# Graph network, second layer's edges: the query rows' transfers issued first in each turn

## The chip, the cores and the metric

One Trainium2 chip, one of its cores. The time is device microseconds of one launch; lower is better. Each kernel's time is the median of its runs. One further execution was recorded with the hardware profiler, and every row shown below comes from that one.

## What is computed

The reference is a stack of two graph layers and two feed-forward layers over 6250 nodes of 256 values, with 100000 edges sorted by their target node. The change touches the second graph layer (`_L1_gnn_ref`), an attention over edges with 4 heads of 32 values:

```python
kj = k[src] + e
alpha = jnp.einsum('ehc,ehc->eh', q[dst], kj) * scale
amax = jax.ops.segment_max(alpha, dst, num_segments=n)
expa = jnp.exp(alpha - amax[dst])
asum = jax.ops.segment_sum(expa, dst, num_segments=n)
alpha = expa / (asum[dst] + 1e-16)
msg = (v[src] + e) * alpha[..., None]
out = jax.ops.segment_sum(msg, dst, num_segments=n)
```

`e` is a projection of 64 edge features to 128 values, `k`, `v` and `q` are node projections of 128 values each. Since the edges are sorted by target, a segment is a run of neighbouring edges.

## The kernel before

The program is one stage after another: first graph layer, first feed-forward layer, second graph layer, second feed-forward layer. All engines meet at a barrier between stages, so what one stage loses or gains is not hidden by another. The stage at issue is `attend_edges`.

The edges are laid out as 128 partitions of 782 columns, so that one partition holds 782 consecutive edges. The 782 columns are cut into T = 46 tiles of BC = 17 columns. Everything is unrolled; no loop counter is left at run time. For each tile t:

- GpSimd gathers key and value rows (1 KB for each edge) from a table in DRAM into `kv[t % 3]`, one indirect DMA for each column, so 17 for a tile (L1573). There are three buffers; ahead of its three parts (columns 0 to 5, 6 to 11, 12 to 16) it waits for `freed`, which VectorE raises in `sum_up(t - 3)`.
- TensorE transposes the edge features (`ea[t % 2]`, L1587) and projects them (L1599) into five PSUM banks, ScalarE copies the transposed features between the two (L1616). PSUM bank g of tile t+1 is written when VectorE has read that bank of tile t.
- VectorE runs `score(t)`: it adds the projection to keys and values (L1682, five instructions), multiplies the keys by the queries (L1685), reduces them to 4 scores an edge (L1686), and forms the running maxima with two scans (L1692, L1693). The last instruction is L1699.
- ScalarE runs `weigh(t)` (exponentials, from L1628 on) and `scale(t)`, 68 short instructions that multiply the values by their weights (L1645), and between these the five copies of features for tile t+2.
- VectorE runs `sum_up(t)`: first L1714 and L1717 (the carried sum), then for each of 17 columns one running sum (L1723 or L1726), and beside each one instruction L1671 of `carry_query(t + 2, k)`, which spreads a target's query row over the edges of its run, in place in `qd`. So the query rows of tile t+2 must be in SBUF when `sum_up(t)` begins.

VectorE's order is `score(0)`, and then for each t `score(t + 1)`, `sum_up(t)`. What is called turn t below is the time from the start of one `sum_up` (L1714) to the start of the next.

The rows of the queries (`qd[t % 2]`, 1088 KB for a tile), the edge features (`ea[t % 2]`, 544 KB) and the stores of the sums (`ob[t % 2]`, 1156 KB) all go through SyncE's one instruction stream. It runs strictly in the written order: a wait in it holds all transfers written behind it. Its waits are: `load_edges(t)` for `ea_used` at least t-1 (TensorE has transposed the whole of tile t-2), `load_queries(t)` for `q_used` at least t-1, and the store of tile t for `done`, at the end of `sum_up(t)`. VectorE raises `q_used` to 1 after it has spread the queries of tiles 0 and 1, and then once in each `sum_up(t)` at its second column, when the other query buffer's last column has been read for the last time.

Of the kernel before, what the change touches and what calls it, by code (L numbers as in the profile page):

```python
# [123 lines left out]
def flat(t, w):  # L124

    return t[:].rearrange("p a b -> p (a b)")
# [1367 lines left out]
def attend_edges(nc, g, s, wedge, keep, reset, qfirst, kvtable, sums, last):  # L1494
# [6 lines left out]
    T = C // BC  # L1501
# [30 lines left out]
    def cols(t):  # L1532
        return slice(t * BC, (t + 1) * BC)

    with s.block() as block:
        @block.sync
        def _(sp):
            def load_edges(t):
                if t >= 2:
                    sp.wait_ge(ea_used, t - 1)  # L1540
                sp.dma_start(ea[t % 2][:], rows[:, cols(t), :]).then_inc(ea_got[t % 2], 16)

            def load_queries(t):
                if t >= 2:
                    sp.wait_ge(q_used, t - 1)
                sp.dma_start(qd[t % 2][:], qrows[:, cols(t), :]).then_inc(q_got[t % 2], 16)

            for t in range(2):
                load_edges(t)
            for t in range(2):  # L1550
                load_queries(t)
            for t in range(2, 4):
                load_edges(t)
            for t in range(T):
                if t + 4 < T:
                    load_edges(t + 4)
                if t + 2 < T:
                    load_queries(t + 2)
                sp.wait_ge(done, t + 1)
                sp.wait_ge(peaked, t + 1)  # L1560
                sp.dma_start(out[:, cols(t), :], ob[t % 2][:]).then_inc(stored[t % 2], 16)
            for h in range(2):
                sp.wait_ge(stored[h], 16 * (T // 2))
# [101 lines left out]
        def _(v):  # L1665
            ln = Links(v, dve)

            def carry_query(t, k):
                before = qd[t % 2][:, k - 1, :] if k else qd[1 - t % 2][:, BC - 1, :]
                col = t * BC + k  # L1670
                return v.scalar_tensor_tensor(out=qd[t % 2][:, k, :], in0=before, scalar=keep[:, col:col + 1],  # L1671
                                              in1=qd[t % 2][:, k, :], op0=ALU.mult, op1=ALU.add)

            def score(t):
                h = t % 2
                keys = kv[t % KV][:, :, 0:MSG]
                v.wait_ge(got[t % KV], 16 * BC * (t // KV + 1))
                for gi, cs in enumerate(groups):
                    part = kv[t % KV][:, cs[0]:cs[0] + len(cs), 0:2 * MSG].rearrange("p c (z m) -> p c z m", z=2)
                    e = pe_[gi][:, 0:len(cs) * P].rearrange("p (c o m) -> p c o m", o=1, m=P).to_broadcast([P, len(cs), 2, P])  # L1680
                    v.wait_ge(e_ready, t * NG + gi + 1)
                    v.tensor_tensor(part, part, e, ALU.add).then_inc(e_read, 1)  # L1682
                v.wait_ge(e_read, (t + 1) * NG)
                ln.settle()
                ln.link(v.tensor_tensor(keys, qd[h][:], keys, ALU.mult))  # L1685
                ln.mark(v.tensor_reduce(sc[:, :, 1:].rearrange("p h c -> p c h"),  # L1686
                                        keys.rearrange("p c (h d) -> p c h d", h=HEADS), AX.X, ALU.add))
                ln.link(v.tensor_copy(sc[:, :, 0:1], mb[1 - h][:, :, BC:B1]))
                v.wait_ge(mapped, 2 * (t + 1))
                if t >= 2:  # L1690
                    v.wait_ge(peaked, t - 1)
                ln.link(v.tensor_tensor_scan(flat(mb[h], HB), flat(fresh[h], HB), flat(sc, HB), 0.0, ALU.add, ALU.max))  # L1692
                ln.link(v.tensor_tensor_scan(flat(top, HB)[:, ::-1], flat(until[h], HB)[:, ::-1], flat(mb[h], HB)[:, ::-1], 0.0,  # L1693
                                             ALU.add, ALU.max))
                if t >= 2:
                    v.wait_ge(weighed, t - 1)
                    v.wait_ge(done, t - 1)
                ln.mark(v.tensor_tensor(wd[h][:, :, 1:], sc[:, :, 1:], top[:, :, 1:], ALU.subtract))
                v.scalar_tensor_tensor(out=wd[h][:, :, 0:1], in0=mb[h][:, :, 0:1], scalar=reset[:, t * BC:t * BC + 1],  # L1699
                                       in1=top[:, :, 1:2], op0=ALU.add, op1=ALU.subtract).then_inc(scored, 1)  # L1700
# [56 lines left out]
                ln.link(carry_query(0, k))  # L1757
            for k in range(BC):
                ln.link(carry_query(1, k))
            v.sem_inc(q_used, 1)  # L1760
            score(0)
            for t in range(T):
                if t + 1 < T:
                    score(t + 1)
# [711 lines left out]
```

## Time and profile before

| | before |
|---|---|
| median of 3 runs | 5634.76 us (5630.25 to 5640.84) |
| profiled execution, its own time | 5637.05 us |
| its span, first to last instruction | 5635.0 us |
| VectorE busy | 3144.0 us (56%) |
| GpSimd busy | 3039.4 us (54%) |
| TensorE matmul busy | 2181.8 us (39%) |
| ScalarE busy | 1697.0 us (30%) |
| indirect gathers L1573 | 782, 875.5 us busy, 353.2 us idle before them |

The busy shares are averages over stages with different limits. The stage at issue runs from about 2213 us to about 3460 us of the span. In the profile a row of the timeline names an instruction by its line, with its output and inputs by the program's names; a bracket at a row's end is the idle time of its engine just before it and what ended that. "issue" is time in which the engine waited for nothing that the profile shows. `SPq` rows are SyncE's DMA issues; their duration is that of the issue, not of the transfer.

### The profile page before, as it was taken

Reading aid. Unit: us, or ns where it says so; the run is one execution under the profiler, and the core shown is the slowest. Engines: PE = TensorE matmul, PEld = TensorE weight load, DVE = VectorE, ACT = ScalarE, POOL = GpSimd, SP = SyncE. Lnnn points to the kernel's source line nnn. Section 1 sums busy time; section 2 is a strip of 40 time slices with the busy share of each in tenths; the row PEclk is TensorE's granted clock in tenths of the full one; section 3 lists DMA queues with packets and bytes.
Section 4 is the critical chain, followed back from the end, with each engine's and each line's share of the span. In section 5 each row is a group of like instructions: output and inputs, shape, how many; then the busy total and the mean of one; then the engine's idle time right before and its main releaser. Section 6 shows DMA issues by size and latency. Waiting matters only on the chain. (4 is left out here: it accounts for less than half of the span.)

```text
span 5635.0 us, 48325 instructions
## 1 busy us (share of the span) xinstructions
PE 2181.8 (39%) x8512; PEld 1628.3 (29%) x8512; DVE 3144.0 (56%) x9492; ACT 1697.0 (30%) x5507; POOL 3039.4 (54%) x3013
## 2 busy tenths in 40 slices
PE   0400000003319987455445542310456665556400
PEld 0300000002217754333333331110445544445300
DVE  4466777777892246777777777685322222222217
ACT  1133333331003311666666664102122212222100
POOL 3477777775000005777777774203377777777750
PEclk9755555556659998555555555655578887878755
DMA  2478888884008004555555552000312222222215
GB/s 79 98 271 304 300 291 299 302 304 135 23 5 364 0 20 141 179 194 189 193 183 194 187 194 100 21 0 27 69 30 40 43 40 38 40 38 40 35 49 195
DMA packets 248261, 740.58 MB, mean 131 GB/s; under 512 B 85474, under 2 KB 140556, under 8 KB 218412
## 3 DMA queue, kind: packets, MB, share of 16 engines
q1 hardware_dynamic: 111596, 487.98, 23.5%
q0 software_dynamic: 121760, 237.55, 16.0%
q10 hardware_dynamic: 14752, 13.51, 0.8%
q14 instruction: 119, 0.97, 0.1%
q8 instruction: 34, 0.56, 0.0%
HBM read 459.94 MB, written 278.91 MB: 131 GB/s over the span
## 5 line engine op out<-in xcount | busy, mean ns | idle before, releaser
L1971 POOL DMA_INDIRECT x1l_ge<-rtable,x1e_src x1024 | 978.7, 956 | 333.2 <-issue 311.4
L1573 POOL DMA_INDIRECT g1e_kv<-kvtable,g_src x782 | 875.5, 1120 | 353.2 <-issue 225.4
L950 POOL DMA_INDIRECT g0e_zg<-ztable,g_src x782 | 771.7, 987 | 265.8 <-issue 243.4
L1645 ACT ACTIVATE g1e_kv<-g1e_kv 128x32 f32<-128x32 f32 x3128 | 689.7, 314 | 0.0
L1599 PE MATMUL g1e_pe<-g_wedge,g1e_eat 64*128 64x128 f32 x1564 | 415.0, 440 | 604.4 <-DVE g1e_kv L1682 582.6
L1599 PEld LDWEIGHTS g1e_pe<-g_wedge,g1e_eat 64*128 64x128 f32 x1564 | 350.3, 324 | 688.8 <-issue 680.4
L761 PE MATMUL car_pr<-car_diag,g_ones 128*128 128x128 f32 x24 | 9.5, 501 | 1234.5 <-DVE car_diag L716 1234.5
L2106 PE MATMUL x1l_ph<-x1l_xt,x1r_w 128*128 128x320 f32 x1280 | 382.8, 459 | 230.6 <-ACT x1l_ht L2150 230.0
L997 DVE SCALAR_TENSOR_TENSOR g0e_ob<-g0e_ob,g0e_wd,g0e_zg 128x256 f32<-128x256 f32 x782 | 381.4, 488 | 71.0 <-ACT g0e_zg L1020 12.4
L2116 PE MATMUL x1l_py<-x1r_w,x1l_ht 128*128 128x256 f32 x1600 | 368.8, 392 | 25.6 <-DVE x1l_yb L2022 25.6
L618 POOL DMA_INDIRECT qfirst<-g1p_q,qs_ai x50 | 49.1, 982 | 603.9 <-DVE qkv_out L1797 603.9
L761 PEld LDWEIGHTS car_pr<-car_diag,g_ones 128*128 128x128 f32 x24 | 6.0, 310 | 1238.2 <-DVE car_diag L716 1238.2
L2106 PEld LDWEIGHTS x1l_ph<-x1l_xt,x1r_w 128*128 128x128 f32 x1280 | 257.8, 203 | 347.7 <-ACT x1l_ht L2150 240.2
L2022 DVE TENSOR_TENSOR x1l_yb<-x1l_py,x1r_b 128x256 f32<-128x256 f32 x200 | 84.7, 424 | 472.9 <-PE x1l_py L2116 472.8
L2116 PEld LDWEIGHTS x1l_py<-x1r_w,x1l_ht 128*128 128x128 f32 x1600 | 316.4, 198 | 74.6 <-DVE x1l_yb L2022 26.0
L1020 ACT ACTIVATE g0e_zg<-g0e_zg,g0e_wd 128x256 f32<-128x256 f32 x782 | 316.9, 494 | 3.5
L970 DVE CUSTOM_DVE_ANT_0 g0e_ea<-g0e_ea,g0e_wew 128x256 f32<-128x256 f32 x782 | 275.7, 417 | 8.9 <-DMA g0e_ea<-in_edge_attr 7.3
L1671 DVE SCALAR_TENSOR_TENSOR g1e_qd<-g1e_qd,g1e_keep 128x128 f32<-128x128 f32 x781 | 268.6, 344 | 13.0 <-DMA g1e_qd<-qfirst 11.8
L555 POOL DMA_INDIRECT seg_rows<-keys,seg_gi x100 | 94.6, 946 | 327.7 <-DVE seg_gi L531 297.9
L2029 DVE TENSOR_TENSOR x1l_sc<-x1l_ge,x1e_adst 128x128 f32<-128x128 f32 x32 | 12.3, 384 | 461.3 <-DMA x1l_ge<-rtable,x1e_src 461.3
L1726 DVE SCALAR_TENSOR_TENSOR g1e_ob<-g1e_ob,g1e_keep,g1e_kv 128x132 f32<-128x132 f32 x736 | 256.1, 348 | 2.5 <-ACT g1e_kv L1645 0.8
L1616 ACT ACTIVATE g1e_eat<-g1e_pt 64x512 f32<-64x512 f32 (+1 forms) x230 | 119.3, 519 | 433.2 <-PE g1e_pt L1587 433.1
(431 smaller groups left out, 4953.1 us busy)
## 6 DMA issues: line engine op xcount, KB each, us to landing
gat_sums<-g0e_ob SPq DMA_DIRECT2D x46, 2193.0 KB, 8.3
g0e_ea<-in_edge_attr SPq DMA_DIRECT2D x46, 2176.0 KB, 13.9
msg_sums<-g1e_ob SPq DMA_DIRECT2D x46, 1156.0 KB, 4.5
qfirst<-f_zero SPq DMA_DIRECT2D x46, 1088.0 KB, 27.0
g1e_qd<-qfirst SPq DMA_DIRECT2D x46, 1088.0 KB, 7.2
expert_outputs<-x1l_yb SPq DMA_DIRECT2D x40, 640.0 KB, 3.0
x1g_y<-expert_outputs SPq DMA_DIRECT2D x10, 2560.0 KB, 9.6
g1e_ea<-in_edge_attr SPq DMA_DIRECT2D x46, 544.0 KB, 4.0
```

The lines of the kernel that those rows point to most:

```text
L950: pool.indirect_dma_start(zg[h][:, k, :], None, ztable, bass.IndirectOffsetOnAxis(ap=g.src[:, col:col + 1], axis=0)).then_inc(z_got[h], 16)
L970: ins = v.tensor_tensor_reduce(ea[h][:, k, :], ea[h][:, k, :], wew[:], 1.0, 0.0, ALU.mult, ALU.add, ew[:, k:k + 1])
L997: ins = v.scalar_tensor_tensor(out=ob[h][:, k, 0:D], in0=before[:, 0:D], scalar=wd[h][:, 0, k:k + 1], in1=zg[h][:, k, 0:D], op0=ALU.mult, ...
L1020: act.activation(zg[h][:, k, 0:D], zg[h][:, k, 0:D], ACT.Copy, scale=wd[h][:, 1, k:k + 1]).then_inc(scaled[h], 1)
L1573: pool.indirect_dma_start(kv[t % KV][:, k, 0:2 * MSG], None, kvtable, bass.IndirectOffsetOnAxis(ap=g.src[:, col:col + 1], axis=0)).then_in ...
L1599: ins = pe.matmul(pe_[gi][:, z * P:(z + 1) * P], eat[n % 2][:, z * P:(z + 1) * P], wedge[:], start=True, stop=True)
L1645: ins = act.activation(vv, vv, ACT.Copy, scale=kv[t % KV][:, k, 2 * MSG + a:2 * MSG + a + 1])
L1671: return v.scalar_tensor_tensor(out=qd[t % 2][:, k, :], in0=before, scalar=keep[:, col:col + 1], in1=qd[t % 2][:, k, :], op0=ALU.mult, op1 ...
L1726: ins = v.scalar_tensor_tensor(out=to, in0=before, scalar=keep[:, col:col + 1], in1=add, op0=ALU.mult, op1=ALU.add)
L1971: pool.indirect_dma_start(ge[k][:, c, :], None, table, bass.IndirectOffsetOnAxis(ap=src[:, col:col + 1], axis=0)).then_inc(got[k], 16)
L2106: ins = pe.matmul(ph[u % 4][:, 0:hw], w1[:, k, ch * P:(ch + 1) * P], xt[:, k, z * hw:(z + 1) * hw], start=(k == 0), stop=(k == 1))
L2116: ins = pe.matmul(py[n % 2][:, 0:D], ht[q % 2][:, c, j * P:(j + 1) * P], w2[:, q * HC + c, :], start=(c == 0), stop=(c == HC - 1))
```

## The change

In SyncE's stream the query transfer of a turn is that of tile t+3 instead of t+2, and it stands first, ahead of the edge features of tile t+4 and of the store of tile t. The query transfer of tile 2 stands ahead of the loop. Before, `q_used` rose ahead of `score(0)`, and now behind it. The meaning of its count stays: it is 1 when buffer 0 may be overwritten by tile 2, and `sum_up(t)` makes it t+2, the value for which `load_queries(t + 3)` waits.

```diff
@@ -1551,11 +1551,12 @@
                 load_queries(t)
             for t in range(2, 4):
                 load_edges(t)
+            load_queries(2)
             for t in range(T):
+                if t + 3 < T:
+                    load_queries(t + 3)
                 if t + 4 < T:
                     load_edges(t + 4)
-                if t + 2 < T:
-                    load_queries(t + 2)
                 sp.wait_ge(done, t + 1)
                 sp.wait_ge(peaked, t + 1)
                 sp.dma_start(out[:, cols(t), :], ob[t % 2][:]).then_inc(stored[t % 2], 16)
@@ -1757,8 +1758,8 @@
                 ln.link(carry_query(0, k))
             for k in range(BC):
                 ln.link(carry_query(1, k))
+            score(0)
             v.sem_inc(q_used, 1)
-            score(0)
             for t in range(T):
                 if t + 1 < T:
                     score(t + 1)
```

SyncE's stream of this stage before, from the first query transfers on (`g1e_qd` are query rows, `g1e_ea` edge features, `msg_sums` the stored sums):

```order
 L1546 DMA g1e_qd<-qfirst 128x2176 x2
 L1541 DMA g1e_ea<-in_edge_attr 128x1088 x3
 L1546 DMA g1e_qd<-qfirst 128x2176
 L1561 DMA msg_sums<-g1e_ob 128x2312
 L1541 DMA g1e_ea<-in_edge_attr 128x1088
 L1546 DMA g1e_qd<-qfirst 128x2176
 L1561 DMA msg_sums<-g1e_ob 128x2312
```

Edges 2, 3 and 4 stand ahead of query transfer 2, and each later query transfer (t+2) stands behind edges t+4. The same place now:

```order
 L1546 DMA g1e_qd<-qfirst 128x2176 x2
 L1541 DMA g1e_ea<-in_edge_attr 128x1088 x2
 L1546 DMA g1e_qd<-qfirst 128x2176 x2
 L1541 DMA g1e_ea<-in_edge_attr 128x1088
 L1562 DMA msg_sums<-g1e_ob 128x2312
 L1546 DMA g1e_qd<-qfirst 128x2176
 L1541 DMA g1e_ea<-in_edge_attr 128x1088
 L1562 DMA msg_sums<-g1e_ob 128x2312
```

Query transfers 2 and 3 now stand together ahead of edges 4, and each turn reads queries t+3, edges t+4, store t. The number of transfers is the same. No instruction of VectorE, ScalarE, TensorE or GpSimd has moved; only VectorE's first raise of `q_used` has.

## Rows read from the trace of the kernel before

**Rows 1.** Waits from 2303 to 3381 us: us in total, times, longest.
```profile
DVE g1e_dc L1714 <- DMA g1e_qd<-qfirst: 265.4, 41, 7.7
...
POOL g1e_kv L1573 <- DVEq L1745: 118.5, 40, 4.4
```

**Rows 2.** Timeline of turn 12: start us, us, engine, line.
```profile
2599.87 0.29 DVE L1714 TENSOR_TENSOR g1e_dc<-g1e_ob,g1e_wd 128x128 f32<-128x128 f32 x1 [7.52 <-DMA g1e_qd<-qfirst]
...
2609.06 0.33 SPq L1561 DMA_DIRECT2D msg_sums<-g1e_ob  x1
...
2609.25 4.94 DVE L1682 TENSOR_TENSOR g1e_kv<-g1e_kv,g1e_pe 128x1024 f32<-128x1024 f32 x5
...
2614.23 2.43 DVE L1685 TENSOR_TENSOR g1e_kv<-g1e_qd,g1e_kv 128x2176 f32<-128x2176 f32 x1
...
2619.12 0.33 SPq L1541 DMA_DIRECT2D g1e_ea<-in_edge_attr  x1
...
2619.49 0.43 SPq L1546 DMA_DIRECT2D g1e_qd<-qfirst  x1
...
2619.89 3.49 ACT L1645 ACTIVATE g1e_kv<-g1e_kv 128x32 f32<-128x32 f32 x16
...
2623.28 0.20 ACT L1628 ACTIVATE g1e_wd<-g1e_wd 128x4 f32<-128x4 f32 x1
...
2626.55 0.31 DVE L1714 TENSOR_TENSOR g1e_dc<-g1e_ob,g1e_wd 128x128 f32<-128x128 f32 x1 [6.24 <-DMA g1e_qd<-qfirst]
```

**Rows 3.** Query transfers, us from issue to landing.
```profile
DMA to landing us min/median/max: 6.7/7.2/11.0
```

**Rows 4.** Timeline of GpSimd in the same turn.
```profile
2603.54 1.02 POOL L1573 DMA_INDIRECT g1e_kv<-kvtable,g_src  x1 [4.04 <-DVEq L1745]
...
2604.86 2.60 POOL L1573 DMA_INDIRECT g1e_kv<-kvtable,g_src  x1 [0.30 <-issue]
...
2615.42 2.05 POOL L1573 DMA_INDIRECT g1e_kv<-kvtable,g_src  x1 [0.30 <-issue]
```

**Rows 5.** Gathers from 2303.2 to 3380.6 us grouped: count, busy, mean ns, idle before.
```profile
L1573 POOL DMA_INDIRECT g1e_kv<-kvtable,g_src x681 | 764.8, 1123 | 313.7 <-issue 195.3 <-DVEq L1745 118.5
```

**Rows 6.** The same, 2214 to 2227.8 us.
```profile
L1573 POOL DMA_INDIRECT g1e_kv<-kvtable,g_src x11 | 10.4, 945 | 3.4 <-issue 3.4
```

**Rows 7.** The same, 3423.5 to 3432.9 us.
```profile
L1573 POOL DMA_INDIRECT g1e_kv<-kvtable,g_src x6 | 7.5, 1250 | 1.8 <-issue 1.8
```

**Rows 8.** The same, 3409.8 to 3435.3 us.
```profile
L1573 POOL DMA_INDIRECT g1e_kv<-kvtable,g_src x17 | 20.5, 1206 | 5.2 <-issue 5.2
```

**Rows 9.** The same, 2846.7 to 2856 us.
```profile
L1573 POOL DMA_INDIRECT g1e_kv<-kvtable,g_src x7 | 7.2, 1028 | 2.1 <-issue 2.1
```

**Rows 10.** Landing of the gathers issued at 2609.10, 2610.42 and 2611.67 us.
```profile
DMA to landing us min/median/max: 4.8/4.8/4.8
...
DMA to landing us min/median/max: 4.2/4.2/4.2
...
DMA to landing us min/median/max: 3.4/3.4/3.4
```

**Rows 11.** Timeline: last gather of tile 1, VectorE in turns 0 and 41.
```profile
2256.22 0.95 POOL L1573 DMA_INDIRECT g1e_kv<-kvtable,g_src  x1 [0.30 <-issue]
...
2276.56 0.29 DVE L1714 TENSOR_TENSOR g1e_dc<-g1e_ob,g1e_wd 128x128 f32<-128x128 f32 x1 [6.45 <-DMA g1e_qd<-qfirst]
...
3380.70 0.29 DVE L1714 TENSOR_TENSOR g1e_dc<-g1e_ob,g1e_wd 128x128 f32<-128x128 f32 x1 [6.41 <-DMA g1e_qd<-qfirst]
```

**Rows 12.** Timeline of the last turns, VectorE and GpSimd.
```profile
3401.14 0.29 DVE L1714 TENSOR_TENSOR g1e_dc<-g1e_ob,g1e_wd 128x128 f32<-128x128 f32 x1
...
3416.72 2.94 POOL L1573 DMA_INDIRECT g1e_kv<-kvtable,g_src  x1 [0.30 <-issue]
...
3434.30 0.94 POOL L1573 DMA_INDIRECT g1e_kv<-kvtable,g_src  x1 [0.30 <-issue]
...
3437.73 4.94 DVE L1682 TENSOR_TENSOR g1e_kv<-g1e_kv,g1e_pe 128x1024 f32<-128x1024 f32 x5 [5.80 <-DMA g1e_kv<-kvtable,g_src]
```

## The prediction

> **What bounds the kernel now.** I read the page first (which engines are busy, and which stage the changed lines belong to), then the waits of that stage alone, then one turn of it instruction by instruction, then GpSimd's row of gathers, and last the few turns at the stage's end, which differ from the others.
>
> The waits of turns 1 to 41 show VectorE idle ahead of L1714 for 265.4 us in 41 waits, 6.5 us each, until a query transfer lands, and GpSimd idle for 118.5 us in 40 waits, 3.0 us each, until VectorE gives a gather buffer back [rows 1]. The reader is to see two engines, each of which waits for something, so neither is full. Turn 12 shows how the two hang together [rows 2]. VectorE works from 2599.87 to 2609.25 (sum_up, 9.38 us) and then on score; its idle time of 6.24 us ahead of 2626.55 began at 2620.31, so score took 11.06 us. Its work is 20.44 us, the turn 26.68 us. The query transfer it waits for was issued at 2619.49, directly behind the edge transfer at 2619.12, and that one waited for TensorE to finish transposing. The transfer needs 7.2 us (6.7 at least) [rows 3]: 2619.49 + 7.1 = 2626.6. The buffer had been free since the second column of the sum_up that began at 2599.87, some 18 us earlier. So the chain of a turn is: features transposed, edge issue, query issue, landing, sum_up. GpSimd's wait is behind it: its gather at 2603.54 could start only when that sum_up had freed the first part [rows 4].
>
> **What the change does to that chain.** The turn averages (3380.70 - 2276.56)/41 = 26.93 us over turns 0 to 40 [rows 11]. Now the transfer for tile t+3 is issued at the second column of sum_up(t), about 1.2 us into it, and is needed at the start of sum_up(t+1), at least 20.44 - 1.2 = 19.2 us later. Against a landing of 7.2 us, 11.0 at most [rows 3], that is 8 us of slack even in the worst case. The wait of 6.5 us goes in every turn from 0 to 41. The trace of before has already done the experiment twice: behind the last edge transfer the queries are issued without one ahead, and at 3401.14 sum_up starts with no idle time, 20.44 us after the one at 3380.70 [rows 11, 12].
>
> The other parts cost nothing, as far as rows tell. Edge transfer t+4 now stands behind a wait for sum_up(t)'s second column: it was issued 9.9 us after the start of score(t+1) (2619.12 against 2609.25), and will be at 11.06 + 1.2 + 0.4 = 12.7 us, 2.8 us later. TensorE wants that tile only in the course of the next turn, some 20 us on, so the cover is large. The store waits for the end of sum_up as before, and both loads are out by then. Queries 2 are issued after score(0) instead of behind edges 4; sum_up(0) waited 6.45 us for them [rows 11], and that goes too. ScalarE finishes scaling tile t at 2623.28, 3.0 us after score ended [rows 2], and sum_up will then already be running, 3 us in. It consumes one column in 0.53 us (9.38 us for 17) and reaches the last four only from about 7 us on, so ScalarE stays ahead by some 4 us.
>
> **What is late next.** Not VectorE. If it were, the turn would be 20.44 us. GpSimd needs more. An undisturbed gather takes (10.4 + 3.4)/11 = 1.25 us with its gap [rows 6], 17 of them 21.3 us. Two things of VectorE's lengthen it:
> - sum_up. With all of it beside gathers (in turns 1 to 41 a part of it fell into GpSimd's wait), six gathers took 7.5 + 1.8 = 9.3 us instead of 7.5 [rows 7]: 1.8 us.
> - L1685, two inputs in SBUF, 2.43 us long. A gather that begins in it ends 0.8 us after it: the one at 2615.42 took 2.05 us instead of 0.95 (instruction over at 2616.66, gather at 2617.47) [rows 2, 4], the one at 3416.72 took 2.94 us [rows 12]. So it costs 1.1 to 2.0 us, by where in the instruction the gather falls.
>
> In the new state VectorE waits for the last gather of a tile, and that fixes where it falls. Call X the start of the last gather and L its landing; score starts at X + L, L1685 at X + L + 4.98 (2614.23 - 2609.25). The next tile's gathers start at X + 1.25, + 2.5 and so on, so while L is under 3.77 the seventh (X + 8.75) is caught and loses L - 1.5; above that the eighth is caught and loses L - 2.75. L is 3.43 at 3434.30, where a store had been issued 2.6 us before [rows 12]. In general it hangs on how long before X the store was issued: 4.8 us right behind it, 4.2 at 1.4 us, 3.4 at 2.6 us [rows 10], the store being at 2609.06 [rows 2]. The store is issued 20.25 us after score starts, so at X + L + 20.25, and a turn P = 21.3 + 1.8 + loss puts the next X at P - L - 20.25 behind it. With L = 3.4: loss 1.9, P = 25.0, X 1.3 us behind the store, so L should be 4.2. With 4.2: loss 1.45, P = 24.5, X right behind the store, L 4.8. With 4.8: loss 2.05, P = 25.1, X again right behind it. It settles at P = 25.0 or swings closely below it. I take **25.0 us**.
>
> Bounds from rows: below, gathers disturbed as little as in the turns of before, without the waits for VectorE: (764.8 + 195.3)/681 x 17 = 24.0, and the gap of 0.3 us that each of the 40 waits covered adds 0.3: 24.3 [rows 5]. Above, tile 45, which never waited: 20.5 + 5.2 = 25.7 us [rows 8].
>
> Does GpSimd then wait for VectorE? sum_up(t) frees its first part 3.7 us in (2603.54 - 2599.87), so at X + 3.4 + 11.1 + 3.7 = X + 18.2, X being the last gather of tile t+1; GpSimd wants the buffer at X + 26. No: 8 us of slack. So it runs through.
>
> **The sum.** The last gather of tile 1 starts at 2256.22 in both kernels, since nothing ahead of it changes. The last of tile 45 comes 44 turns later: before at 3434.30, now at 2256.22 + 44 x 25.0 = 3356.2. That is 78 us less. VectorE waited for this gather before too (5.80 us [rows 12]), so what follows is the same, except that its L may be 4.8 and not 3.4: 1 us back. 77 us. The later stages begin behind a barrier and have the same work. The profiled execution took 5637.05 us (span 5635.0), so 5560; the median of the runs is 2.3 us lower, and I predict 5558 us. With 24.3 us a turn it is 5637 - 109 - 2 = 5526, with 25.7 it is 5588.
>
> So of VectorE's 272 us of waits (265 and the one of turn 0) only a third becomes time saved. The rest turns into waits for gathers ahead of L1682, about 25.0 - 20.4 = 4.6 us a turn.
>
> **Rivals.**
> - *GpSimd is hardly slowed by sum_up* (5495). In the turn from 2841.76 none of its gathers was held for long: seven took 7.2 + 2.1 = 9.3 us instead of 8.8 [rows 9], 0.5 us instead of 1.8. With P = 21.3 + 0.5 + 1.8 = 23.6 the last gather is at 3294.6 and 140 us are saved. For it: only that turn. Against it: the same seat in rows 4, where the gather at 2604.86 took 2.60, in nearly all turns, and rows 7. The Trainium skill ("SBUF — State Buffer", "Who interferes with whom") states that a VectorE instruction with two SBUF inputs blocks a GpSimd instruction that reads SBUF, until the first to issue is done. Rows 2 and 4 agree for L1685. By that rule a gather beside sum_up, whose instructions last 0.35 us, would lose at most that much, which speaks for this rival; the 1.65 us lost at 2604.86 speak against it.
> - *Nothing gained* (5635). The wait would only change its name: if SyncE reached the query transfer late, for instance held by the store ahead of it, L1714 would go on waiting 6 us. The store is issued at the end of sum_up(t-1) and the wait for q_used ends in the next, so I see no holder. The two turns of rows 12 speak against it.
> - *Slower* (5665): gathers and VectorE collide more. Without its wait, sum_up lies wholly beside gathers, and these share the DMA engines with the queries too. It decides at 26.9 - 21.3 = 5.6 us of loss in a turn; above that the kernel is slower. At 27.5 us the last gather is at 3466, 32 us later. The most seen is 25.7 - 21.3 = 4.4 us [rows 8].
> - *VectorE bound*, 20.44 us a turn, would need 17 gathers in less than 17 undisturbed ones take. No chance of its own.
>
> **Numbers.** Forecast case (24.3 to 25.7 us a turn) 0.87, less disturbed 0.07, nothing gained 0.03, slower 0.03. What a measurement can tell from no change is about 0.2%, 11 us. So faster 0.94, within it 0.03, slower 0.03. The range is 5518 to 5590: the bounds of the turn, and downward some way to the less disturbed case.
>
> **What would show it.** No idle time ahead of L1714; idle time of 4 to 5 us ahead of L1682 in nearly every turn, ended by a gather; no wait of GpSimd for VectorE (L1745); the query issue ahead of the edge issue, about 1.2 us into each sum_up; gathers 25 us apart from tile to tile, one of them held by L1685. I am wrong if L1714 still waits, if L1682 doesn't, or if the turn is under 24.3 or over 25.7 us.

## The result, and the profile after

Four runs of the changed kernel give a median of 5563.61 us (5554.19 to 5567.71), the kernel before beside them 5634.25. The ratio is 0.9871, 95% interval 0.9854 to 0.9888: 71 us, or 1.3%, faster. The forecast was 5558, range 5518 to 5590. The profiled execution has a span of 5565.8 us, 69 less than before.

That is the result of one series, a set of executions taken side by side on one chip. In later series the same kernel took 5575, 5630 and 5562 us, always with the kernel before within 3 us of 5634. So the gain was 71, 59, 7 and 70 us. Series 2, 3 and 4 ran on three different chips of the same kind; for the first the record names none. No chip was slower as a whole, since the kernel before took the same time on all. The experiments show where the gain went in the third.

The page's groups for the gathers and for VectorE's first instruction of score, in the kernel after (busy us, mean ns, idle time before and what ended it):

```profile
L1574 POOL DMA_INDIRECT g1e_kv<-kvtable,g_src x782 | 915.9, 1171 | 244.3 <-issue 237.9
L1683 DVE TENSOR_TENSOR g1e_kv<-g1e_kv,g1e_pe 128x1024 f32<-128x1024 f32 (+1 forms) x230 | 227.5, 1056 | 219.8 <-DMA g1e_kv<-kvtable,g_src 219.8
```

The gathers' idle time fell from 353 to 244 us, because GpSimd hardly waits for VectorE any more, and their busy time rose from 875.5 to 915.9. The waits of the stage (2303 to 3300 us; total, times, longest) answer to [rows 1]:

```profile
ACT g1e_eat L1617 <- PE g1e_pt L1588: 310.7, 39, 9.0
POOL g1e_kv L1574 <- issue: 205.0, 673, 0.3
DVE g1e_kv L1683 <- DMA g1e_kv<-kvtable,g_src: 190.4, 40, 5.8
```

The wait of L1714 (now L1715) for the queries is gone, and so is GpSimd's for VectorE. In their place VectorE waits 190.4/40 = 4.8 us a turn for the tile's last gather. One turn of the timeline, to be laid beside [rows 2, 4]:

```profile
2703.56 0.29 DVE L1715 TENSOR_TENSOR g1e_dc<-g1e_ob,g1e_wd 128x128 f32<-128x128 f32 x1
...
2704.61 0.33 SPq L1546 DMA_DIRECT2D g1e_qd<-qfirst  x1
...
2704.98 0.44 SPq L1541 DMA_DIRECT2D g1e_ea<-in_edge_attr  x1
...
2706.18 1.81 POOL L1574 DMA_INDIRECT g1e_kv<-kvtable,g_src  x1 [0.30 <-issue]
...
2708.29 1.01 POOL L1574 DMA_INDIRECT g1e_kv<-kvtable,g_src  x1 [0.30 <-issue]
...
2709.61 1.55 POOL L1574 DMA_INDIRECT g1e_kv<-kvtable,g_src  x1 [0.30 <-issue]
...
2711.47 1.02 POOL L1574 DMA_INDIRECT g1e_kv<-kvtable,g_src  x1 [0.30 <-issue]
...
2712.75 0.33 SPq L1562 DMA_DIRECT2D msg_sums<-g1e_ob  x1
2712.79 1.02 POOL L1574 DMA_INDIRECT g1e_kv<-kvtable,g_src  x1 [0.30 <-issue]
...
2717.65 4.95 DVE L1683 TENSOR_TENSOR g1e_kv<-g1e_kv,g1e_pe 128x1024 f32<-128x1024 f32 x5 [4.66 <-DMA g1e_kv<-kvtable,g_src]
...
2719.12 0.95 POOL L1574 DMA_INDIRECT g1e_kv<-kvtable,g_src  x1 [0.30 <-issue]
...
2722.63 2.43 DVE L1686 TENSOR_TENSOR g1e_kv<-g1e_qd,g1e_kv 128x2176 f32<-128x2176 f32 x1
2722.87 3.01 POOL L1574 DMA_INDIRECT g1e_kv<-kvtable,g_src  x1 [0.30 <-issue]
...
2728.71 0.30 DVE L1715 TENSOR_TENSOR g1e_dc<-g1e_ob,g1e_wd 128x128 f32<-128x128 f32 x1
```

The query issue stands 1.05 us into sum_up, the edge issue behind it. The store at 2712.75 and the tile's last gather at 2712.79 go out together, the gather lands about 4.8 us later, and score begins at 2717.65. The next tile's gather that begins in L1686 (before: L1685) takes 3.01 us: it ends 0.8 us after that instruction. The turn is 25.15 us. The last gather of tile 45 and the first instruction of the next stage:

```profile
3367.10 1.02 POOL L1574 DMA_INDIRECT g1e_kv<-kvtable,g_src  x1 [0.30 <-issue]
...
3402.99 1.03 DVE L706 TENSOR_SCALAR_CACHE_REDUCE car_run<-g_dstf 128x782 f32<-128x782 f32 x1 [4.25 <-PEq L1535]
```

The last gather is 3434.30 - 3367.10 = 67.2 us earlier [rows 12]; that carries nearly all of the 69 us.

### The profile page after: what moved, and what is told of

The parts are those of the page before. It is cut to its first block and busy times, and to the rows that moved or that the text cites. A ratio compares the mean times of both kernels' runs of the same rounds, so it can differ in the third digit from the quotient of the medians.

```text
span 5565.8 us, 48325 instructions
## 1 busy us (share of the span) xinstructions
PE 2175.2 (39%) x8512; PEld 1622.8 (29%) x8512; DVE 3143.6 (56%) x9492; ACT 1697.8 (31%) x5507; POOL 3080.4 (55%) x3013
## 5 line engine op out<-in xcount | busy, mean ns | idle before, releaser
L1574 POOL DMA_INDIRECT g1e_kv<-kvtable,g_src x782 | 915.9, 1171 | 244.3 <-issue 237.9
L2117 PE MATMUL x1l_py<-x1r_w,x1l_ht 128*128 128x256 f32 x1600 | 368.9, 392 | 25.1 <-DVE x1l_yb L2023 25.1
L1683 DVE TENSOR_TENSOR g1e_kv<-g1e_kv,g1e_pe 128x1024 f32<-128x1024 f32 (+1 forms) x230 | 227.5, 1056 | 219.8 <-DMA g1e_kv<-kvtable,g_src 219.8
```

The costliest lines, as they stand in the source:

```text
L1574: pool.indirect_dma_start(kv[t % KV][:, k, 0:2 * MSG], None, kvtable, bass.IndirectOffsetOnAxis(ap=g.src[:, col:col + 1], axis=0)).then_in ...
L2117: ins = pe.matmul(py[n % 2][:, 0:D], ht[q % 2][:, c, j * P:(j + 1) * P], w2[:, q * HC + c, :], start=(c == 0), stop=(c == HC - 1))
```

## The experiments

The theory (A): once the queries are early, GpSimd's 17 gathers set the turn. They need 17 x 1.25 = 21.3 us plus what VectorE's instructions with two inputs in SBUF hold them up. The rivals were VectorE's own chain, the bytes moved, and the place of the queries relative to the store. All runs, in four series that share their runs of the kernel before; "turn" is the distance of the last gathers of tiles 1 and 45, divided by 44, in the trace:

| series | kernel | median us | before beside it | turn us |
|---|---|---|---|---|
| 1 | changed kernel | 5563.6 | 5634.3 | 25.22 |
| 2 | changed kernel again | 5575.1 | 5634.3 | 25.60 |
| 2 | queries ahead of edges only | 5557.0 | 5634.3 | 24.91 |
| 2 | 16 gathers | 5510.0 | 5634.3 | 23.91 |
| 2 | one input in place of two | 5479.4 | 5634.3 | 23.38 |
| 3 | changed kernel again | 5629.8 | 5637.0 | 26.71 |
| 3 | queries ahead of edges only | 5629.0 | 5637.0 | 26.79 |
| 3 | store later | 5616.0 | 5637.0 | 26.40 |
| 3 | more VectorE work | 5637.5 | 5637.0 | 26.80 |
| 4 | changed kernel again | 5561.7 | 5631.2 | 25.13 |
| 4 | no query spreading | 5469.8 | 5631.2 | 23.08 |
| 4 | pauses in sum_up | 5470.5 | 5631.2 | 23.13 |

The kernel before has 26.77 us, in both of its traces.

**The changed kernel again.** The base of the second series.

> The changed kernel once more, as the base for the others on the same chip. All theories: 5563 us within 10, a turn of 25.2 us.

5575.06 us (5567.78 to 5583.23), ratio 0.9889 (0.9872 to 0.9905). It is just outside the 10 us, and its turn is 25.60.

**Queries ahead of the edges, not ahead of the store.**

```diff
-            load_queries(2)
             for t in range(T):
-                if t + 3 < T:
-                    load_queries(t + 3)
+                if t + 2 < T:
+                    load_queries(t + 2)
                 if t + 4 < T:
                     load_edges(t + 4)
```

> Only part of the change: in each turn the query transfer is still that of tile t+2, but it stands ahead of the edge transfer t+4. So it is issued right behind the store of tile t-1, at the start of score(t+1), 11 us ahead of its use, and not a turn ahead. Theory A (the harm was the wait for the edge buffer that stood ahead of the queries; GpSimd's gathers bound the turn once it is gone): landing is up to 7.2 us plus the store's 4.5, about 11, so L1714 waits for less than 1 us, and that is inside VectorE's 4.6 us of slack: 5560 us within 10, same as the changed kernel. Theory B (the queries must be ahead of the store, a turn early): L1714 still waits 3 us or more, and the time lies at 5590 or above.

5557.03 us, ratio 0.9866 (0.9849 to 0.9882). The first theory holds: in its trace too no sum_up waits for queries. The waits of its stage:

```profile
POOL g1e_kv L1573 <- issue: 185.8, 610, 0.3
DVE g1e_kv L1682 <- DMA g1e_kv<-kvtable,g_src: 156.1, 21, 9.3
```

The wait for gathers comes in about every second turn (21 times, 7.4 us each); over the 36 turns of that window it is 4.3 us a turn, much as before. It was 18 us faster than the changed kernel, so it was repeated:

> The query transfer of tile t+2 ahead of the edges, behind the store of tile t-1, a second time, against the changed kernel on one chip. Theory A (only the place ahead of the edges matters): within 0.3% of the changed kernel, on either side. Theory B (the first pair, 5557 against 5575 us, was a real gain of the later issue): again 15 us or more below the changed kernel.

5629.03 us against 5629.76 beside it. No difference there: the harm was the wait for the edge buffer ahead of the queries, and the place ahead of the store is worth nothing measurable. The 18 us of the first pair did not come back.

**16 gathers for each tile.**

```diff
                     for k in range(cut[n], cut[n + 1]):
+                        if t >= KV and k == BC - 1:
+                            continue
```

The counts that others wait for are lowered to match.

> The changed kernel with 16 gathers instead of 17 for each tile from tile 3 on (the last column keeps old rows, so its sums are of other data). Theory A (GpSimd's issue of gathers sets the turn): 43 gathers fewer at 1.25 us is 54 us, so 5509 us. Theory B (the bytes of all transfers set it): 0.13 of 5.0 MB less in a turn, 2.6% of 25.1 us, 28 us in all, so 5535. Theory C (VectorE's chain sets it): no change, 5563.

5509.98 us, ratio 0.9784 (0.9768 to 0.9801). That is 65 us less than the changed kernel beside it, 54 less than in series 1. Of the 65, 54 is the time of the 43 gathers left out; the rest is that the gathers beside sum_up lost 0.4 us a turn less than in the base (2.15 against 2.59, added up over their rows). VectorE's chain and the bytes (28 us) are out; GpSimd's issue sets the turn.

**An instruction with one input in the place of L1686.**

```diff
-                ln.link(v.tensor_tensor(keys, qd[h][:], keys, ALU.mult))
+                ln.link(v.tensor_reduce(sc[:, :, 1:].rearrange("p h c -> p c h"),
+                                        keys.rearrange("p c (h d) -> p c h d", h=HEADS), AX.X, ALU.add))
```

> The changed kernel with the multiplication by the queries (two inputs in SBUF, 2.42 us) left out and a second reduction of the same keys in its place (one input in SBUF, 2.42 us). VectorE's time stays. Theory A (a gather that begins in the multiplication is held until it ends, and this is 2.0 us of the turn of 25.1): no gather of 2.9 us any more, turn 23.1 us, 44 x 2.0 = 88 us less, 5475. Theory B (the long gather comes from something else that happens at that time, such as the transfers in flight): it stays at 2.9 us, and the time at 5563.

5479.40 us, ratio 0.9720 (0.9703 to 0.9736), 96 us below the changed kernel beside it (88 expected). That the two are so near is partly luck. In the base beside it the gather beside the multiplication lost 1.7 us a turn, 75 us in all, and here it loses nothing; the other 0.5 us a turn comes from gathers beside sum_up (2.10 against 2.59). GpSimd beside the new instruction:

```profile
2639.20 2.42 DVE L1686 TENSOR_REDUCE g1e_sc<-g1e_kv 128x68 f32<-128x2176 f32 x1
2640.23 0.95 POOL L1574 DMA_INDIRECT g1e_kv<-kvtable,g_src  x1 [0.30 <-issue]
2641.49 0.95 POOL L1574 DMA_INDIRECT g1e_kv<-kvtable,g_src  x1 [0.30 <-issue]
```

VectorE is busy just as long, and the gather beside it takes 0.95 us instead of 2.9. So it is this kind of instruction that held it, not that VectorE was busy or transfers were in flight. The two differ in their inputs (two or one) and also in the size of their output. A large output alone doesn't hold a gather: L1683 writes 128x1024 values to SBUF in about 1 us, with one input in SBUF and one in PSUM, and the gather of 2719.12 that begins beside it took 0.95 us. The inputs are what matters by the rule of the Trainium skill ("SBUF — State Buffer", "Who interferes with whom") that was weighed ahead of the result: an instruction with two inputs in SBUF blocks one of GpSimd's that reads SBUF, and one with a single input outside the two-port modes doesn't. The trace agrees, 0.95 against 2.9 us.

**The store later.**

```diff
                 sp.wait_ge(peaked, t + 1)
+                sp.wait_ge(e_read, min((t + 2) * NG + 1, T * NG))
                 sp.dma_start(out[:, cols(t), :], ob[t % 2][:]).then_inc(stored[t % 2], 16)
```

> The changed kernel, but the store of tile t waits until VectorE has read the first bank of score(t+2), about 1 us after that score began, instead of going out at the end of sum_up(t). Nobody needs it for some 14 us. Theory A (the store beside the last gather makes it land 4.8 us after its start instead of 2.9, and with that the gather caught by the multiplication loses 2.0 instead of 1.4 us): turns of 24.5 us instead of 25.1, 44 x 0.6 = 26 us less than the changed kernel on the same chip, about 5540. Theory B (the losses of the gathers beside VectorE are drawn anew whatever the landing is): no difference from the changed kernel.

> The changed kernel again, as the base on the same chip: 5555 to 5583 us as in its runs so far.

The base of this series did not come out in its range: 5629.76 us (5615.78 to 5636.02, 11 runs), ratio 0.9988. The later store took 5615.97, 13.8 us less, where 26 was expected, and not the 5540 that supposed a faster base. The turn explains the size. In this base it was already 26.7 us long, so the last gather lay behind the store and landed in 3.1 us on average instead of 4.8, and the later store could only bring that to 2.8: 0.3 us, and the turn shortened by 0.31. The gather beside the multiplication lost 1.27 us a turn in place of 1.55, as the theory has it.

What makes the base slow stands in GpSimd's timeline, here one turn of it:

```profile
2721.20 0.29 DVE L1715 TENSOR_TENSOR g1e_dc<-g1e_ob,g1e_wd 128x128 f32<-128x128 f32 x1
...
2722.41 1.09 POOL L1574 DMA_INDIRECT g1e_kv<-kvtable,g_src  x1 [0.30 <-issue]
2723.81 1.80 POOL L1574 DMA_INDIRECT g1e_kv<-kvtable,g_src  x1 [0.30 <-issue]
2725.92 2.87 POOL L1574 DMA_INDIRECT g1e_kv<-kvtable,g_src  x1 [0.30 <-issue]
2729.10 2.34 POOL L1574 DMA_INDIRECT g1e_kv<-kvtable,g_src  x1 [0.30 <-issue]
2731.74 0.94 POOL L1574 DMA_INDIRECT g1e_kv<-kvtable,g_src  x1 [0.30 <-issue]
```

The first two lose what they lose in the first trace (1.81 us for the one at 2706.18). The third and fourth start in the same places of sum_up as there (4.7 and 7.9 us in), but last 2.87 and 2.34 us where 1.02 was common. All gathers of the two stages grouped, first the changed kernel of series 3 (2303 to 3360 us), then that of series 4:

```profile
L1574 POOL DMA_INDIRECT g1e_kv<-kvtable,g_src x673 | 854.0, 1269 | 205.0 <-issue 204.4 <-DVEq L1746 0.6
```

```profile
L1574 POOL DMA_INDIRECT g1e_kv<-kvtable,g_src x715 | 840.2, 1175 | 217.8 <-issue 217.8
```

(1.269 - 1.175) x 17 is 1.6 us a turn, and 70 us over 44 turns: that is the whole difference between the two series (68 us).

How often this happens can be counted, over turns 0 to 43 of each trace of the changed kernel. The gather that begins 4.7 us into sum_up lasts over 2 us in 1 of 40 turns in series 1, 17 of 41 in series 2, 34 of 41 in series 3 and 1 of 40 in series 4. For the one at 7.9 us it is 3, 9, 35 and 0 of 40. The whole loss beside sum_up is 1.96, 2.59, 3.86 and 1.84 us a turn.

The lengths follow from where a held gather ends. In all of these traces nearly every gather that lasts over 1.2 us ends about 4.4, 7.6 or 10.2 us after sum_up began, wherever it started: 2.6 + 1.81, then 4.7 + 2.87 or 6.05 + 1.55, then 7.9 + 2.34. These times lie 0.7 to 0.9 us behind the three places where VectorE raises `freed`: the first lets GpSimd go on 3.7 us in [rows 4], the second comes six columns later (6 x 0.53 = 3.2 us), the third at the end of sum_up. So a gather, once it is held, stays held until the next of these places. That it is the raise that ends the hold fits, but no run here moved the raises.

**More VectorE work.**

```diff
                                        in1=top[:, :, 1:2], op0=ALU.add, op1=ALU.subtract).then_inc(scored, 1)
+                ln.mark(v.tensor_reduce(extra[:].rearrange("p h c -> p c h"),
+                                        keys.rearrange("p c (h d) -> p c h d", h=HEADS), AX.X, ALU.add))
```

> The changed kernel with one more reduction (one input in SBUF, 2.42 us) at the end of each score, its result unused. Theory A (VectorE has 4.6 us to spare in a turn and GpSimd sets it): no loss, and if anything a gain, since the store now goes out 2.4 us behind the last gather, which then lands in 2.9 us: 5540 to 5575. Theory C (VectorE's chain sets the turn and its wait for the gathers is only where the idle time is booked): 45 x 2.4 = 109 us more, 5675.

5637.50 us, 7.7 more than the base beside it. 109 us of work went in and the time rose by 8, so VectorE's chain does not set the turn. The gain that the theory thought possible isn't there; its range supposed the base of series 1.

**What holds a gather beside sum_up.** The third base, and three more.

> The changed kernel again, as the base. Its time has depended on the occasion: 5563, 5575 and 5630 us, while the kernel before stood at 5634 to 5637 each time. In the trace of the last, the gathers beside sum_up lose 4.3 us a turn (single ones of 2.87 and 2.34 us), in that of the first 1.8. Either is expected here.

5561.65 us, ratio 0.9875 (0.9860 to 0.9890). The losses are those of series 1.

```diff
-                        ln.mark(carry_query(t + 2, k))
```

> The changed kernel without the instructions that spread the queries inside sum_up (the queries are then wrong). Sum_up's remaining instructions of 0.35 us, two inputs in SBUF, then stand 0.44 us apart with 0.09 us between them, where they overlapped before. Theory A (a gather is held while such instructions follow on each other without a gap, and goes in the first gap): no gather beside sum_up over 1.4 us, loss under 1 us, a turn of about 24 us: 5510 wherever it runs. Theory B (the 2.3 to 2.9 us come from GpSimd itself or from the transfers): they stay, and the time stays within 20 us of the changed kernel's on the same chip.

5469.79 us, ratio 0.9715 (0.9700 to 0.9730), 92 us below the base. Gathers beside the thinned sum_up:

```profile
2544.45 7.08 DVE L1727 SCALAR_TENSOR_TENSOR g1e_ob<-g1e_ob,g1e_keep,g1e_kv 128x132 f32<-128x132 f32 x16
2544.75 0.95 POOL L1574 DMA_INDIRECT g1e_kv<-kvtable,g_src  x1 [0.30 <-issue]
2546.00 0.94 POOL L1574 DMA_INDIRECT g1e_kv<-kvtable,g_src  x1 [0.30 <-issue]
2547.25 1.03 POOL L1574 DMA_INDIRECT g1e_kv<-kvtable,g_src  x1 [0.30 <-issue]
```

None beside sum_up takes over 1.08 us, less than even the theory had allowed (a turn of 24 us and 5510; it is 23.1 and 5470). This kernel leaves work out. The next one adds work:

```diff
                         ln.mark(carry_query(t + 2, k))
+                        ln.mark(v.memset(pause[:], 0.0))
```

> The changed kernel with one memset of one value a lane behind each of the 17 query spreads in sum_up: an instruction with no input, which lets the pair of two-input instructions end before the next begins. VectorE does more work, about 0.1 us x 17 = 1.7 us, inside its 4.6 us or more of slack. Theory A: a gather beside sum_up is held 0.6 us at most, none lasts over 1.6 us there, the loss is about 1.8 us wherever it runs. So the turn is 25 us: 5560, the same as the changed kernel in its good case and some 60 us less than in its bad case. Theory B: no effect on the gathers, and the time is the changed kernel's on the same chip.

5470.49 us (5468.47 to 5476.21), ratio 0.9716 (0.9703 to 0.9729). The kernel computes the whole reference, does 44 x 17 = 748 instructions more, and is 91 us (1.6%) faster than the changed kernel beside it and 161 us (2.8%) faster than the kernel before. Part of its sum_up:

```profile
2708.50 0.35 DVE L1728 SCALAR_TENSOR_TENSOR g1e_ob<-g1e_ob,g1e_keep,g1e_kv 128x132 f32<-128x132 f32 x1
2708.52 0.06 DVE L1742 MEMSET g1e_pause<- 128x1 f32 x1
2708.77 0.34 DVE L1673 SCALAR_TENSOR_TENSOR g1e_qd<-g1e_qd,g1e_keep 128x128 f32<-128x128 f32 x1
2709.04 0.35 DVE L1728 SCALAR_TENSOR_TENSOR g1e_ob<-g1e_ob,g1e_keep,g1e_kv 128x132 f32<-128x132 f32 x1
...
2709.49 0.97 POOL L1575 DMA_INDIRECT g1e_kv<-kvtable,g_src  x1 [0.30 <-issue]
...
2710.77 1.06 POOL L1575 DMA_INDIRECT g1e_kv<-kvtable,g_src  x1 [0.31 <-DVEq L1748]
...
2712.13 1.04 POOL L1575 DMA_INDIRECT g1e_kv<-kvtable,g_src  x1 [0.30 <-issue]
```

A column takes 0.54 us where it took 0.53, so the memset costs next to nothing, and no gather beside sum_up lasts over 1.1 us in any of 44 turns. The expectation (0.6 us of hold, 5560) had the cause and missed the size by 90 us. The loss beside sum_up fell from 1.84 to 0.46 us a turn, which is 61 us of the 91. Another 27 us come from the multiplication: with the shorter turn its gather falls at another place in it and loses 1.35 us instead of 1.97. What stays in the turn is 21.3 us of gathers and these two.

> The kernel before once more, for its trace. If the gathers beside sum_up lose more on this occasion than in the first trace (1.9 us a turn), GpSimd's wait for VectorE ahead of them is shorter by as much (it was 3.0 us), and the time stays at 5635.

It took 5629.41 us. Its gathers, grouped over the window of [rows 5]:

```profile
L1573 POOL DMA_INDIRECT g1e_kv<-kvtable,g_src x680 | 762.6, 1121 | 313.3 <-issue 195.0 <-DVEq L1745 118.3
```

That is the row of the first trace to within 0.3%. But series 4 was a favourable one, so it doesn't say what the kernel before does where the changed one is slow. The condition in its expectation did not arise. Both traces of the kernel before lose 1.9 us a turn beside sum_up, nearly all of it in the gather that begins 5.0 us in and ends at 7.6.

**What stays open.** What is different in series 3 from the others. It ran on a chip of its own, but each chip was used for one series only, so chip and occasion can't be told apart. Within one series all runs of one kernel agree within 21 us, and between series only the kernels without slack in GpSimd move. Long and short outcomes of the same gather occur in every trace, in other proportions, though gathers and VectorE instructions lie at the same places of sum_up to within 0.02 us. One thing shows how little is needed. In turn 21 of every trace of the changed kernel, and of the kernel before, VectorE's stream slips by 0.02 to 0.03 us from the tenth column on. Here are the same two rows of turns 20 and 21 in the first trace of the changed kernel; their sum_ups began at 2778.93 and 2804.02:

```profile
2784.57 0.35 DVE L1727 SCALAR_TENSOR_TENSOR g1e_ob<-g1e_ob,g1e_keep,g1e_kv 128x132 f32<-128x132 f32 x1
...
2784.98 1.55 POOL L1574 DMA_INDIRECT g1e_kv<-kvtable,g_src  x1 [0.30 <-issue]
```

```profile
2809.68 0.35 DVE L1727 SCALAR_TENSOR_TENSOR g1e_ob<-g1e_ob,g1e_keep,g1e_kv 128x132 f32<-128x132 f32 x1
...
2810.07 1.04 POOL L1574 DMA_INDIRECT g1e_kv<-kvtable,g_src  x1 [0.30 <-issue]
```

The VectorE instruction begins 5.64 and 5.66 us into sum_up, the gather 6.05 us in both times, and it is held once and not the other time. Series 2 and 4 have the same pair in the same turns. So a difference of some hundredths of a microsecond between the two engines goes with another outcome, and what separates the series may be finer than the profile resolves; that is not shown. Whether the pauses hold in a series like the third wasn't tried.

## Why the prediction was right, and where it was not

- *The chain of a turn and its removal*: right. No sum_up waits for queries; the queries now land in 5.0 us in the middle (before 7.2 [rows 3]), still far ahead of their use. That the edges behind them cost nothing was right too: VectorE's only long wait is that for gathers.
- *What is late next*: right. GpSimd never waits for VectorE, VectorE waits 4.8 us a turn for the last gather (4.6 forecast), and one gather fewer in a turn takes 54 to 65 us off.
- *The turn*: 25.2 us over all, 25.0 forecast; in the settled stretch 25.1, with the store and the last gather together and a landing of 4.8, as the sum has it. A few turns of 25.9 to 26.2 us make the rest: 44 x 0.2 = 10 us, against which other stages were 3 us shorter.
- *Where the gather is caught*: right. It is the eighth, begins in L1686 and loses 2.06 us (2.05 in the sum), and the one-input kernel shows that this instruction holds it.
- *The step that failed* is the 1.8 us that sum_up costs, and the upper bound of 25.7 us. Both took for a property of the kernel what differs from series to series: they rest on two windows of one trace. In series 3 the same gathers lose 3.9 us a turn on average (4.3 where both later ones are held), the turn is 26.7 and the time 5630, beyond the stated range. The rival "slower" named this collision and its threshold of 5.6 us of loss in a turn; the loss there was 26.7 - 21.3 = 5.4, just short of it. The kernel did not become slower (0.9988, interval 0.9978 to 0.9997), but nearly all of the gain was gone, and no case of the forecast had that outcome with that cause: "nothing gained" has the time, but puts it down to late queries. That the first series was one of the two with few held gathers was luck; nothing in the prediction spoke of it.
- *The rival "hardly slowed"* was right on what is possible: with a memset between the columns the loss beside sum_up falls to 0.46 us, the 0.5 of that rival, and 5470 us lies below even its 5495. For the changed kernel itself it was wrong: no series lost less than 1.84 us a turn there.
- *The rule of the Trainium skill* ("SBUF — State Buffer", "Who interferes with whom"), as the prediction read it, lets one hold last no longer than one instruction. Where it and the traces differ, the measurement decides: gathers of 1.81 to 2.87 us beside instructions of 0.35 us are held over several of them in a row, and the pauses show that this ends where an instruction without an SBUF input comes between.
- [rows 9] already showed, within one trace, that a gather in the same seat has two outcomes. That should have widened the range upward as well as downward. It is not a typical turn, though: it is turn 21, in which VectorE's stream slips.

## What to carry to other kernels

In a queue that runs in order, a transfer must not stand behind a wait for a buffer that comes free late; here one swapped pair of issues brings all of the gain, and more lead brings nothing measurable. When the wait goes, ask what the next engine's time consists of, and whether another chip or another occasion would show the same: an engine with 3 us of slack hides a variable loss that one at its limit passes on in full. Where GpSimd issues gathers beside a stream of VectorE instructions with two SBUF inputs, try a cheap instruction without an input in the stream, as the memset here, and look at the duration of single gathers.

## What the runs showed of the hardware

- A gather that starts in a two-input VectorE instruction of 2.42 us ends 0.8 us after it (3.01 us instead of 0.95); beside a reduction of the same length it takes 0.95.
- Beside two-input instructions of 0.35 us that follow on each other every 0.26 us, single gathers take 0.94 to 2.88 us, the held ones mostly 1.55, 1.81, 2.34, 2.60 or 2.87. With 0.44 us from one to the next, or a memset of 0.06 us behind every second one, 0.94 to 1.08.
- Nearly all held gathers end about 4.4, 7.6 or 10.2 us into sum_up, 0.7 to 0.9 us behind a place where VectorE raises the semaphore for a freed part of the buffer.
- Beside an instruction with one input in SBUF and one in PSUM that writes 1024 values a partition to SBUF, a gather takes 0.95 us.
- One and the same kernel had medians of 5562 to 5630 us in four series, at least three of them on different chips, with the kernel before at 5631 to 5637 in the same ones.
- A gather's landing was 4.8 us when a store went out with it, and 2.8 when the store was held back.
